# Rotary projection of queries and keys: one product each, with the exchange of the pair halves done by VectorE's addressing

## What was changed

- Queries and keys are projected once each (two triples for each row and not four). The weights are ordered so that the two halves of a head lie 64 rows apart. VectorE multiplies the bank with the cosines (128 rows), and with the sines in two products of 64 rows, each of which reads the other 64 rows of the bank.
- The parts are written to DRAM in four transfers each and not two.
- The work in the gaps is dealt anew on all engines (not all of it is shown: GpSimd's and ScalarE's steps of the rotation move by one or two gaps). The keys' projection is in gap 4, the queries' of the row behind it in gap 10. The copies of V out of PSUM (two of 64 rows) move from VectorE to ScalarE.
- In the filling part there are two projections for each row and not four; ScalarE's queue loads half of the first key stack and the sine table; the feed-forward's second product and the V projection of the first row, and the loads of an expert's weights, move into step -1; the rotation and the splits of row 1 move the other way, from step -1 into the filling part.

```diff
-    def parts_view(dram, half):
-        return dram[half, 0:3 * DH, :].rearrange("(c d) (s n) -> d s c n", c=3, n=S)\
+    def parts_view(dram, half, u):
+        return dram[half, 0:3 * DH, :].rearrange("(c d) (s n) -> d s c n", c=3, n=S)[4 * u:4 * u + 4]\
             .rearrange("d s c n -> (d s) c n")
...
-        w_rope_hi = sb("w_rope_hi", [128, 4, D], fp32r)
-        w_rope_lo = sb("w_rope_lo", [128, 4, D], fp32r)
+        w_rope_hi = sb("w_rope_hi", [128, 2, D], fp32r)
+        w_rope_lo = sb("w_rope_lo", [128, 2, D], fp32r)
...
-            return ring_ps[i // 2][:, BANK * (i % 2):BANK * (i % 2) + BANK] if b < -1 else misc_ps[:, :]
+            return ring_ps[0 if b == -3 else 2][:, BANK * i:BANK * i + BANK] if b < -1 else misc_ps[:, :]
...
-            sp.dma_start(sinT[:, :], sin_dram).then_inc(rope_loaded, 16)
...
-                    sp.dma_start(parts_view((q_parts_dram, k_parts_dram)[qk], half),
-                                 parts[64 * half:64 * half + 64, qk, :, :]).then_inc(parts_written[qk][half], 16)
+                    for u in range(2):
+                        rows_u = slice(64 * u + 32 * half, 64 * u + 32 * half + 32)
+                        sp.dma_start(parts_view((q_parts_dram, k_parts_dram)[qk], half, u), parts[rows_u, qk, :, :])\
+                          .then_inc(parts_written[qk][half], 16)
...
-                load_stack(-2, 2, 0, 0, 0, 1)
-                load_experts(-2, 0)
+
+                load_stack(-2, 2, 0, 0, 0, 1, (0,))
...
+                if b == -1:
+                    load_experts(-2, 0)
...
+            for n in range(4):
+                nc.scalar.dma_start(sinT[32 * n:32 * n + 32, :], sin_dram[32 * (n // 2):32 * (n // 2) + 32, :])\
+                  .then_inc(rope_loaded, 16)
...
+            def load_first_k(g):
+                act.wait_ge(parts_written[1][0], 32)
+                src = k_parts_dram[0, 0:3 * DH, g * HALF_COLS:(g + 1) * HALF_COLS].rearrange("(c d) n -> d c n", c=3)
+                for _, row, n in RUNS:
+                    nc.scalar.dma_start(k_stack[0][ROW_GROUP * g + row:ROW_GROUP * g + row + n * DH, 0:HALF_COLS],
+                                        src[:, 0:n, :]).then_inc(stack_loaded[0], 16)
...
-            def copy_first_v():
-                act.wait_ge(pad_ready, 8)
-                act.wait_ge(v_ps_done, 1)
+            def copy_v(b, par):
+                if b == -1:
+                    act.wait_ge(pad_ready, 8)
+                act.wait_ge(v_ps_done, at(1, b, 1, 0))
                 for r in range(2):
-                    nc.scalar.activation(v_pad[0][64 * r:64 * r + 64, :, :, 16 * r:16 * r + 8],
+                    nc.scalar.activation(v_pad[1 - par][64 * r:64 * r + 64, :, :, 16 * r:16 * r + 8],
...
-                if c == 0 and has(2) and b != -1:
+                if c == 1 and has(1) and b != -1:
                     pe.wait_ge(relu_done, at(FC, b, 1, 1))
-                    project(b, 2, par, 1)
-                if c == 1 and has(1) and b != -1:
-                    if has(2):
-                        pe.wait_ge(rope_done, at(4, b, 2, 1))
-                    else:
-                        pe.wait_ge(relu_done, at(FC, b, 1, 1))
                     ffn1(b, 1, 1 - par, 2)
                 if c == 2 and has(0):
                     transpose_max(b, 0, 1)
-                if c == 2 and has(2) and b != -1:
+                if c == 2 and has(1) and b != -1:
                     pe.wait_ge(relu_done, at(FC, b, 1, 2))
-                    project(b, 2, par, 2)
-                if c == 3 and has(1) and b != -1:
-                    if has(2):
-                        pe.wait_ge(rope_done, at(4, b, 2, 2))
-                    else:
-                        pe.wait_ge(relu_done, at(FC, b, 1, 2))
                     ffn1(b, 1, 1 - par, 3)
                 if c == 4 and has(2) and b != -1:
                     pe.wait_ge(relu_done, at(FC, b, 1, 3))
-                    project(b, 2, par, 3)
+                    project(b, 2, par, 1)
                 if c == 5 and has(1) and b != -1:
                     if has(2):
-                        pe.wait_ge(rope_done, at(4, b, 2, 3))
+                        pe.wait_ge(rope_done, at(6, b, 2, 5))
                     else:
                         pe.wait_ge(relu_done, at(FC, b, 1, 3))
                     project_v(par)
...
-                if c == 9 and has(3):
-                    pe.wait_ge(relu_done, at(FC, b, 2, 0))
-                    project(b, 3, 1 - par, 0)
-                if c == 10 and has(-1) and b != B - 1:
-                    if has(3):
-                        pe.wait_ge(rope_done, at(4, b, 3, 0))
-                    elif has(2):
+                if c == 9 and has(-1) and b != B - 1:
+                    if has(2):
                         pe.wait_ge(relu_done, at(FC, b, 2, 0))
                     elif has(1):
                         pe.wait_ge(ffn_done, at(1, b, 1, 0))
                     else:
                         pe.wait_ge(out_done, at(1, b, -2, 0))
                     project_out(b)
-                if c == 11 and has(2):
+                if c == 10 and has(3):
                     if has(-1):
                         pe.wait_ge(out_done, at(1, b, -1, 0))
                     else:
-                        pe.wait_ge(rope_done, at(4, b, 3, 0))
+                        pe.wait_ge(relu_done, at(FC, b, 2, 0))
+                    project(b, 3, 1 - par, 0)
+                if c == 11 and has(2):
+                    if has(3):
+                        pe.wait_ge(rope_done, at(6, b, 3, 2))
+                    else:
+                        pe.wait_ge(out_done, at(1, b, -1, 0))
                     ffn1(b, 2, par, 1)
...
-                pe.wait_ge(w_ready, 14)
-                for i in range(4):
+                pe.wait_ge(w_ready, 6)
+                for i in range(2):
                     project(-3, 3, 0, i)
...
-                    if c == 0:
-                        pe.wait_ge(rope_done, 4)
-                    project(-2, 3, 1, c)
-                ffn2(-1, 1)
-                pe.wait_ge(ffn_done, 1)
-                project_v(1)
+                    if c < 2:
+                        project(-2, 3, 1, c)
+
+            def fill_gap(c):
+
+                if c == 1:
+                    ffn2(-1, 1)
+                if c == 3:
+                    pe.wait_ge(ffn_done, 1)
+                    project_v(1)
...
+                    if b == -1:
+                        fill_gap(c)
...
-                w_rope = hT[:, :, 0:D]
+                w_rope = hT[:, 0:2, 0:D]
                 dve.wait_ge(w_loaded, 16)
                 for qk in range(2):
                     for half in range(2):
                         src = wqkv_sb[:, qk * D + 64 * half:qk * D + 64 * half + 64]\
-                            .rearrange("k (h d) -> k d h", d=DH)
-                        plain, swapped = (w_rope[:, 2 * qk + i, 64 * half:64 * half + 64]
-                                          .rearrange("k (d h) -> k d h", d=DH) for i in range(2))
-                        nc.vector.tensor_copy(plain, src).then_inc(w_ready, 1)
-                        nc.vector.tensor_copy(swapped[:, 0:4, :], src[:, 4:8, :]).then_inc(w_ready, 1)
-                        nc.vector.tensor_copy(swapped[:, 4:8, :], src[:, 0:4, :]).then_inc(w_ready, 1)
-
-                dve.wait_ge(w_ready, 12)
+                            .rearrange("k (h u d) -> k u d h", u=2, d=DH // 2)
+                        dst = w_rope[:, qk, :].rearrange("k (u v d h) -> k v u d h", u=2, v=2, d=DH // 2)
+                        nc.vector.tensor_copy(dst[:, half], src).then_inc(w_ready, 1)
...
-            def rope(b, off, i):
-                dve.wait_ge(proj_done, at(4, b, off, i))
-                dst, table = ((rope_a, cosT), (rope_b, sinT))[i % 2]
-
-                if later(v := at(2, b, off - 1, i // 2)):
+            def rope(b, off, qk):
+                dve.wait_ge(proj_done, at(2, b, off, qk))
+
+                if later(v := at(2, b, off - 1, qk)):
                     dve.wait_ge(part2_done, v)
-                nc.vector.tensor_tensor(dst[:, i // 2, :], proj_bank(b, i), table[:, :], ALU.mult)\
-                  .then_inc(rope_done, 1)
+                bank = proj_bank(b, qk)
+                nc.vector.tensor_tensor(rope_a[:, qk, :], bank, cosT[:, :], ALU.mult).then_inc(rope_done, 1)
+                for u in range(2):
+                    nc.vector.tensor_tensor(rope_b[64 * u:64 * u + 64, qk, :], bank[64 - 64 * u:128 - 64 * u],
+                                            sinT[64 * u:64 * u + 64, :], ALU.mult).then_inc(rope_done, 1)
...
-            def copy_v(b, par):
-                if b == 0:
-                    dve.wait_ge(pad_ready, 8)
...
-                        if has(2) and b != -1:
-                            rope(b, 2, 1)
                     if c == 11 and b == B - 1:
                         normalise_last(0)
                     if c == 1 and b == B:
@@ -1231,34 +1242,35 @@
                     if c == 2:
```

(157 more changed lines are left out.)

24 lines of the change are left out of this document (7 added, 17 removed).

## The computation

```python
def _apply_rope(x, cos, sin):
    half = x.shape[-1] // 2
    x1, x2 = (x[..., :half], x[..., half:])
    return jnp.concatenate([x1 * cos - x2 * sin, x2 * cos + x1 * sin], axis=-1)
...
    qkv = x @ w_qkv
    q, k, v = jnp.split(qkv, 3, axis=-1)
...
    q = _apply_rope(q, cos, sin)
    k = _apply_rope(k, cos, sin)
    scores = jnp.einsum('bhqd,bhkd->bhqk', q, k) * scale
    scores = jnp.where(causal, scores, jnp.finfo(scores.dtype).min)
    attn = jax.nn.softmax(scores, axis=-1)
    out = jnp.einsum('bhqk,bhkd->bhqd', attn, v)
    return out @ w_out
...
    top1 = jnp.argmax(jnp.einsum('bh,he->be', x.mean(axis=1), Wr) + br, axis=-1)
    h = jax.nn.relu(jnp.einsum('bnh,bhf->bnf', x, W1[top1]) + b1[top1][:, None, :])
    out = jnp.einsum('bnf,bfh->bnh', h, W2[top1]) + b2[top1][:, None, :]
...
xn = _layernorm(x, axis=-1)
x = x + attention(xn, w_qkv, w_out) + ffn(xn, Wr, br, W1, b1, W2, b2)
```

## Where the time went without the edit

| what | value |
|---|---|
| time, median of 3 (lowest to highest) | 626.39 us (623.91 to 627.19) |
| profiled execution: time, span | 627.66 us, 625.9 us |
| granted TensorE clock, mean | 0.978 of full speed |
| busy TensorE | 568.4 us (91%), 9068 products |
| busy VectorE | 499.2 us (80%), 1007 instructions |
| busy ScalarE | 399.2 us (64%), 516 instructions |
| busy GpSimd | 466.0 us (74%), 797 instructions |

### Profiler output for the unedited kernel

The page is one execution under the profiler, slowest core; times in us unless marked ns, Lnnn a source line. Parts: engine busy times, 40 slices in busy tenths (PEclk is TensorE's granted clock), DMA queues, the critical chain, the costliest instruction groups (busy, mean ns, idle before and its releaser), DMA issues. The chain is left out here.

```text
span 625.9 us, 23400 instructions
## 1 busy us (share of the span) xinstructions
PE 568.4 (91%) x9068; PEld 326.6 (52%) x9068; DVE 499.2 (80%) x1007; ACT 399.2 (64%) x516; POOL 466.0 (74%) x797
## 2 busy tenths in 40 slices
PE   2566899999999999999999998999999999988885
PEld 2343464656556555655556564655656465544533
DVE  4679898898988888888888896898888888868712
ACT  1322767767675767768576765767677676656592
POOL 3744778889797987889797986879788585853464
PEclk9796999999999999999999998999999999999999
DMA  4434353544545464454535454353545545353121
GB/s 133 112 115 118 95 151 112 144 148 129 160 116 146 121 172 140 125 162 116 162 112 170 115 166 148 101 157 110 160 118 149 147 120 160 88 152 85 57 58 50
DMA packets 90022, 79.83 MB, mean 128 GB/s; under 512 B 26158, under 2 KB 73774, under 8 KB 89902
## 3 DMA queue, kind: packets, MB, share of 16 engines
q1 hardware_dynamic: 82026, 69.96, 40.1%
q10 hardware_dynamic: 7888, 8.39, 3.9%
HBM read 52.40 MB, written 25.13 MB: 124 GB/s over the span
## 5 line engine op out<-in xcount | busy, mean ns | idle before, releaser
L1078 DVE TENSOR_REDUCE block_max<-ring_ps 128x16 f32<-128x1024 f32 x288 | 341.0, 1214 | 31.7 <-PE ring_ps L814 30.0
L625 ACT ACTIVATE probs<-ring_ps 128x1024 f32<-128x1024 f32 x288 | 283.6, 1023 | 106.4 <-PE ring_ps L775 103.8
L492 POOL TENSOR_SCALAR_AFFINE_SELECT probs<-probs 64x256 f32<-64x256 f32 x512 | 202.4, 411 | 95.3 <-ACT probs L625 68.7
L839 PE MATMUL pv_ps<-probs,v_pad 128*32 128x512 f32 (+7 forms) x2048 | 159.1, 417 | 4.8 <-POOL probs L492 2.2
L775 PE MATMUL ring_ps<-q_stack,k_stack 51*64 51x512 bf16 (+7 forms) x2048 | 115.3, 289 | 8.1 <-DVE block_max L1078 3.6
L814 PE MATMUL ring_ps<-k_stack,q_stack 48*64 48x512 bf16 (+7 forms) x2048 | 116.0, 288 | 0.0
L839 PEld LDWEIGHTS pv_ps<-probs,v_pad 128*32 128x32 f32 x2048 | 50.9, 109 | 81.8 <-issue 59.7
L805 PE MATMUL ring_ps<-mask 64*64 64x128 bf16 (+1 forms) x1152 | 68.2, 224 | 13.7 <-DVE block_max L1078 4.7
L645 ACT ACTIVATE hT<-misc_ps,b_sb 128x512 f32<-128x512 f32 x64 | 44.0, 688 | 51.6 <-PE misc_ps L877 51.5
L775 PEld LDWEIGHTS ring_ps<-q_stack,k_stack 51*64 51x64 bf16 x2048 | 46.8, 105 | 52.7 <-issue 43.8
L805 PEld LDWEIGHTS ring_ps<-mask 64*64 64x64 bf16 x1152 | 35.3, 106 | 55.9 <-issue 48.0
(11 more groups left out here) (81 smaller groups left out, 647.8 us busy)
## 6 DMA issues: line engine op xcount, KB each, us to landing
w_sb<-in_L_ffn_W_dram SPq DMA_DIRECT2D x32, 256.0 KB, 2.9
pv_dram<-pv_sb ACTq DMA_DIRECT2D x30, 256.0 KB
q_parts_dram<-parts SPq DMA_DIRECT2D x32, 192.0 KB, 2.8
k_parts_dram<-parts SPq DMA_DIRECT2D x32, 192.0 KB, 3.0
q_stack<-q_parts_dram SPq DMA_DIRECT2D x64, 96.0 KB
k_stack<-k_parts_dram SPq DMA_DIRECT2D x64, 96.0 KB
x_in<-in_L_attn_x_dram SPq DMA_DIRECT2D x16, 256.0 KB, 3.5
q_stack<-q_parts_dram SPq DMA_DIRECT2D x64, 64.0 KB
```

The costliest lines, as they stand in the source:

```text
L492: pool.affine_select(out=view, in_=view, compare_op=ALU.is_ge, fill=0.0, base=0, pattern=[[0, view.shape[1]], [1, KB]], channel_multiplier ...
L625: nc.scalar.activation(probs[:, k % 9, :], scores_buf(k)[:, :], ACT.Exp, scale=SCALE)\
L839: last = nc.tensor.matmul(pv_ps[32 * p:32 * p + 32, KB * j:S], v_pad[par][:, j, PH * half + p, :], probs[:, ch, col:col + S - KB * j], sta ...
L1078: nc.vector.tensor_reduce(block_max[:, k // 9, k % 9, :], max_buf(k)[:, :].rearrange("q (a c) -> q a c", c=KB), AX.X, ALU.max).then_inc(bl ...
```

## On the chip

Change in run time: +7.7%.

| | before | after |
|---|---|---|
| time, median | 626.6 us (623.91 to 627.19) | 676.51 us (675.7 to 679.48) |
| ratio to before, 95% interval | | 1.0771 (1.0732 to 1.0809) |
| span of the profiled execution | 625.9 us | 674.0 us |
| mean granted TensorE clock | 0.978 | 0.949 |
| first and last exponential of the scores start at | 63.6 and 612.4 us | 64.7 and 660.2 us |

The kernel became 50 us slower; 602 us were forecast. The last row of the table says where: from the first to the last exponential the 16 rows took 548.8 us before (34.3 us for each) and 595.5 us after (37.2 us). The filling part and the end moved by 1.1 and 0.3 us only: the loss is in the steps, 2.9 us in each.

The account below looks back on a forecast made before the run. The prediction took TensorE to bound the steps. From 626.4 us it took 25 us for triples in the steps and 3 us in the filling part, and added 4 us of waits for maxima: 602 us, range 593 to 613 us.

Parts of the forecast that it names:

- 25 us of products taken off TensorE in the steps: In the steps, two triples of 0.90 us leave each row: 1.8 us for each of fourteen rows, 25 us saved.
- 3 us in the filling part: Other two rows, in the filling part: fewer weights to order and the feed-forward's second product moved behind; 3 us saved, a guess.
- 4 us given back to VectorE: At 32.3 us a row VectorE is 93% busy beside TensorE, so waits for block maxima take back 4 us.
- TensorE is the limit, busy 35.3 of 36 us.: In the steps TensorE was taken as the limit, busy 35.3 of 36 us, with VectorE at 32.
- Half the rows save nothing: one more product for each projection.: On VectorE, 64 rows cost as much as 128: 1.4 us more, offset by 1.4 us of V copies; load stays 30 us.
- The strongest way to the other side: Keys' chain from gap 4 to the next step's stack has no slack, grows 2 us a row; kernel ends near 629 us.

## Looking back

### Why the prediction was wrong

602 us were forecast, from 25 us of products taken off TensorE in the steps, 3 us in the filling part and 4 us given back to VectorE. Measured were 676.5 us, ratio 1.0771.

**The main cause.** The kernel's rows became 2.9 us longer for two reasons that have nothing to do with how much TensorE has to do. One is an order of GpSimd's work: the change moved the queries' remainder (GpSimd's first subtraction of the split into three parts), which waits for a ScalarE copy, from gap 3 to gap 1, ahead of the layer norm and the masks. With only the remainder, the ScalarE copy behind it and the last part back in their old gaps the kernel after took 649.4 us, ratio 1.0311 and not 1.0771: 4.6%, 29 us. The other is VectorE's third rotary product of 0.69 us for each projection: left out alone (and with it the exchange of the halves), it brought the ratio to 1.035 in one run, 4.2% or 26 us. With both cures the kernel took 629.5 us, ratio 1.0059, so together they are 7.1% or 45 us of the 7.7%; 11 us of this go with either cure, and neither is clearly the larger. Against both stands a saving on TensorE that brought nothing that can be measured.

**"TensorE is the limit, busy 35.3 of 36 us."** This is the step that failed first. With queries and keys projected once, in the old gaps and with as many VectorE products as before (the exchange of the halves left out), the kernel took 626.5 us, ratio 1.0004 (0.9966 to 1.0041), where the 25 us alone would have given about 601. With two triples less in each row, TensorE's waits for the exponentials went from 2.0 to 15.7 us, and for the maxima from 8.3 to 14.0 us. The reading of this is that TensorE's high busy share hid that it is paced by others: the score chunks go through three buffers, so its products can run only two or three chunks ahead of VectorE's maxima and ScalarE's exponentials, which empty them, and the triples filled time in which it would have waited. That this ring is the mechanism is what the waits say; no run with a fourth buffer was made. Nor is it shown that all of the saving went there: in that run VectorE's two rotary products stand in one piece of 1.3 us and not in two gaps, and the 5.7 us more of waits for the maxima can come from that. The 13.7 us more for the exponentials are a wait for another engine, ScalarE. The Trainium skill has the warning ("Perfetto Trace Analysis", "Identifying the Most-Contended Engine"): the busy share of the products is not a good measure of how near TensorE is to its limit, and the share of its weight loads, beside the share of its peak arithmetic, is to be taken. In the kernel before the loads were busy 41.2 of 72 us (57%) where the products had 98%, and VectorE had 63.5 us (88%), more than any engine but TensorE: by that page VectorE was the engine to spare. The runs agree: less work for TensorE gave nothing, and 19 us more for VectorE cost 14.6 us.

**"Half the rows save nothing: one more product for each projection."** Right: 688 ns for 64 rows, 692 for 128. The step behind it was wrong, that 1.4 us more for a row are paid by the two V copies that leave VectorE, and that only 4 us come back. The place of the work seems to count, and not only its sum. The three products stand in one row of 2.1 us between two block maxima, and the V copies left another gap. On the kernel before, cutting the sine products in two (19 us more on VectorE, nothing else) cost 2.3% (1.5 to 3.2%), 14.6 us; with the single projection and the old gaps the third product made the difference between 1.0004 and 1.032, 3.2% or 20 us, that is all of its own time. VectorE was 86% busy from 72 to 502 us of the kernel before, and work added to it still lengthened the kernel by about three quarters of its own time or more.

**The redealing of GpSimd and ScalarE was left out of the sum.** The prediction had no term for the jobs that change their place, which puts them at nothing. In the trace of after GpSimd stands still 2.5 us for ScalarE's copy in gap 1, the masks come late, and the attention sums wait 25.1 us in all, in the row looked at 1.95 us in gap 4. An exchange of two lines, the layer norm ahead of the remainder, took the kernel from 676.5 to 652.6 us, ratio 1.036 in one run. The sums' wait fell by 23 us, and the scores' wait for the maxima rose by 8 us. The clock adds to the loss: nine times from 72 to 450 us TensorE stood idle for a spot, in the one shown for 1.4 of 2 us, and then ran most of 4 us at half its clock. The granted clock of 0.95 in the 430 us from 72 us (1.00 before) bounds that part by 21 us there, the loss if TensorE had set the time alone; some 33 us were lost in this stretch (11.6 rows at 2.9 us). How the loss divides between wait and clock was not measured, since they come together. The Trainium skill ("Perfetto Trace Analysis", "Matmul Optimizations") says that matmuls should run back to back because TensorE's power follows its use; the traces agree: the clock fell behind the idle spots, to a mean of 0.95 from 300 to 372 us, and with the layer norm ahead of the remainder it was 1.00 in the same stretch.

**The strongest way to the other side** was that the keys' chain grows by 2 us a row, by the extra product and two more transfers, and the kernel ends near 629 us. TensorE shows no wait for the keys' stack in the steps of after, so it was the wrong mechanism, and too small.

**The filling part** was to give 3 us. The first score product came 1.5 us earlier (37.6 for 39.1 us), but the first exponential 1.1 us later (64.7 for 63.6 us). The third rotary product has its share in this: left out of the kernel after, the first exponential started at 63.2 us, and with the single projection alone and the old filling part at 63.7 us without it and 66.8 us with it. So it is not the feed-forward product and V moved into step -1 that lost the gain, as far as one profiled execution of each kernel tells.

**What stays open**: how the 11 us that go with either cure come about, what in the remaining 0.6% comes from the other moves, and whether an exchange of rows with fewer VectorE products, or with the products apart in other gaps, would turn the free time of TensorE into a gain.

### What to carry to other kernels

Before work taken from the busiest engine is counted as time, ask what sets its starts: where its products go through a few buffers that other engines empty, a share of 98% can hide that it is paced by them; here 25 us less work by the prediction's count gave nothing. In such a pipeline price an addition to the engine that empties the buffers at nearly its full time, even at 86% busy (19 us more cost 14.6 us), and look at how long it stands in one piece between two releases. And read a redealing as a change of order in each engine's queue: a job that waits for another engine delays everything behind it, so put it behind what others wait for.

### What the runs showed of the hardware

VectorE's products on PSUM of 64 and of 128 rows by 512 took the same time, 688 and 692 ns in the kernel after, where the 64 rows read lie in the other half than those written; with the 64 rows in the same half, on the kernel before with its sine products cut in two, it was 687 ns. TensorE's granted clock fell to 0.61 and 0.54 in the two stretches of 2 us behind one in which it was busy 0.63 us, and was 1.00 again in the third. The same idle spot does not always cost the clock. With one sine product in the kernel after, the sums waited equally long in two rows that follow each other, here in that run's timeline:

```profile
301.72 1.07 PE L871 MATMUL pv_ps<-probs,v_pad 128*32 128x448 f32 x16 [1.93 <-POOL probs L495]
...
338.38 1.94 PE L871 MATMUL pv_ps<-probs,v_pad 128*32 128x448 f32 x16 [1.93 <-POOL probs L495]
```

The stretch of 2 us from 338 us had a granted clock of 0.61 and the next one 0.54, while none from 300 to 310 us was below 0.9.
